# Turning the second batch's tiles on VectorE and through transfers within SBUF

**Profiler page.** One profiled execution on the slowest core, in us unless ns is written; L12 is line 12 of the kernel. 1 busy time (PEld: TensorE's weight loads), 2 busy tenths in 40 slices (PEclk: granted clock), 3 DMA queues, 4 the chain that ended last, 5 costly groups with the idle time before them and its releaser, 6 DMA issues.

```text
span 668.4 us, 10575 instructions; the slowest of 8 cores (665.1 to 668.4 us)
## 1 busy us (share of the span) xinstructions
PE 643.5 (96%) x3280; PEld 306.7 (46%) x3280; DVE 319.9 (48%) x667; ACT 373.9 (56%) x516; POOL 192.2 (29%) x192
## 2 busy tenths in 40 slices
PE   2988999999999999999999999999999999999998
PEld 1544544444444444444445544444444444444443
DVE  5775369862664285447424444671270335126131
ACT  4776745781677188537812444578157618815750
POOL 2158993002400510240034667100330150033001
PEclk9998999999999999999999999999999999999999
DMA  8848999153531544155233000000340050034003
GB/s 245 294 62 119 166 220 165 35 183 103 212 128 64 186 152 166 45 185 182 96 118 134 2 1 1 0 1 1 107 145 1 19 201 33 0 98 155 1 8 120
DMA packets 25270, 69.43 MB, mean 104 GB/s; under 512 B 2688, under 2 KB 7808, under 8 KB 25216
## 3 DMA queue, kind: packets, MB, share of 16 engines
q1 hardware_dynamic: 12384, 43.02, 20.1%
q0 software_dynamic: 12688, 25.69, 16.3%
q10 hardware_dynamic: 144, 0.03, 0.0%
HBM read 61.40 MB, written 16.78 MB: 117 GB/s over the span
## 4 chain that ended last, share of the span: by engine, by line
PE 84%; DVE 9%; issue 3%; DMA 2%; ACT 1%; POOL 0%; DVEq 0%; ACTq 0%; POOLq 0%; SPq 0%
PE s L395 17%; PE s L381 16%; PE q L349 15%; PE s L341 15%; PE s L312 14%; PE s L388 4%; PE s L324 2%; DVE bnout L471 2%; DMA stage<-x 2%; DVE csum L553 1%; PE tb L275 1%; DVE bnout L472 1%; DVE bc L561 1%; ACT xT L702 1%; DVE stage L586 1%
## 5 line engine op out<-in xcount | busy, mean ns | idle before, releaser
L842 ACT ACTIVATE hb<-s,fb1c 128x512 bf16<-128x512 f32 x256 | 172.0, 689 | 101.1 <-PE s L341 100.7
L341 PE MATMUL s<-pT,v1sb 128*128 128x512 bf16 x512 | 148.4, 379 | 0.0
L349 PE MATMUL q<-hb,u2sb 128*128 128x512 bf16 x512 | 148.4, 379 | 0.0
L312 PE MATMUL s<-xT 128*128 128x512 bf16 (+3 forms) x640 | 123.2, 353 | 3.5 <-DVE hb L538 2.0
L968 POOL DMA_DIRECT2D out<-stage x31 | 17.8, 573 | 363.0 <-DVE stage L616 358.1
L395 PE MATMUL s<-w2sb,cf 128*128 128x512 bf16 x512 | 117.0, 379 | 0.0
L381 PE MATMUL s<-w2sb,xT 128*128 128x512 bf16 x512 | 117.0, 379 | 0.0
L616 DVE TENSOR_TENSOR stage<-s,stage 128x512 f32<-128x512 f32 x64 | 42.0, 687 | 125.0 <-PE s L395 125.0
L312 PEld LDWEIGHTS s<-xT 128*128 128x128 bf16 x640 | 60.4, 99 | 62.6 <-issue 7.1
L960 POOL TENSOR_TENSOR stage<-stage,b2b 128x1024 f32<-128x1024 f32 x32 | 76.0, 2378 | 43.7 <-DMA stage<-x 43.5
L886 POOL TENSOR_TENSOR cf<-cf,scaled 128x512 f32<-128x512 f32 (+2 forms) x72 | 77.5, 1094 | 30.0 <-ACT scaled L738 29.4
(11 more groups left out here) (74 smaller groups left out, 463.6 us busy)
## 6 DMA issues: line engine op xcount, KB each, us to landing
stage<-x SPq DMA_DIRECT2D x80, 512.0 KB, 4.4
out<-stage POOLq DMA_DIRECT2D x31, 512.0 KB, 3.3
w2sb<-W POOLq DMA_DIRECT2D x8, 512.0 KB, 23.0
v1sb<-V POOLq DMA_DIRECT2D x4, 512.0 KB, 6.0
u2sb<-U POOLq DMA_DIRECT2D x4, 512.0 KB, 9.3
b2b<-b SPq DMA_DIRECT2D x1, 512.0 KB, 13.0
u1sb<-U POOLq DMA_DIRECT2D x1, 512.0 KB, 7.5
v2sb<-V POOLq DMA_DIRECT2D x1, 512.0 KB, 28.3
```

Of the source, the lines that this page charges most:

```text
L312: ins = e.matmul(sbank[bank][:, 0:w], own[:, dc * 512 + s_ * 128:dc * 512 + (s_ + 1) * 128], other[:, dc * 512:dc * 512 + w], start=(dc == ...
L341: ins = e.matmul(sbank[bank][:, :], v1sb[:, rc * 4096 + fc * 128:rc * 4096 + (fc + 1) * 128], pT[t][:, rc * 512:(rc + 1) * 512], start=(rc ...
L349: ins = e.matmul(qbank[rc][:, :], u2sb[:, fc * 256 + rc * 128:fc * 256 + (rc + 1) * 128], hbf[fc % 4][:, :], start=(fc == 0), stop=(fc == 31))
L842: e.activation(out=hbf[fc % 4][:, :], in_=sbank[bank][:, :], func=AFT.Gelu_apprx_tanh, bias=fb1c[:, fc:fc + 1]).then_inc(s_free[bank], 1)
```

**Timings so far.**

- time, median of 3 runs: 673.39 us (672.52 to 692.23)
- the profiled execution's own time: 669.92 us
- its span, slowest core: 668.4 us (cores: 665.1 to 668.4)
- TensorE matmuls busy: 643.5 us, 96% of the span
- VectorE busy: 319.9 us, 48%
- ScalarE busy: 373.9 us, 56%
- GpSimd busy: 192.2 us, 29%
- TensorE's share of the chain that ended last: 84%
- packets of DMA: 25270, 69.43 MB

**Computes.**

```python
def layer(x):                                   # x [16, 2048, 1024] f32
    xn = layernorm(x)                           # eps 1e-5, no scale or shift
    # attention-like part
    n = xn * rsqrt(max(sum(xn * xn, -1), 1e-12))
    sim = einsum('bnd,bmd->bnm', n, n)          # 2048 x 2048 per sequence
    c = softplus(sum(relu(sim), -1, keepdims=True) @ W1 + b1)   # W1 [1, 1024]
    a = concatenate([xn, c], -1) @ W2           # W2 [2048, 1024]
    # low-rank feed-forward part, rank 256, hidden width 4096
    f = gelu((xn @ U1) @ V1 + fb1, approximate=True) @ U2 @ V2 + b2
    return x + a + f
```

**Change tried.** For batch 1 TensorE's transposes and ScalarE's copies are gone. VectorE normalises a tile into `xntok[0]` and turns it there in blocks of 32x32, in one instruction over 128x1024, into one of two buffers `turned`, which share memory with `scaled`. Each block is then turned in itself, but of the 16 blocks of a 128x128 chunk only the four on the diagonal lie at the partitions where `xT` needs them. SyncE issues 16 transfers within SBUF for each tile, one for each pair of source and destination quarter, each of 32 partitions x 8 chunks x 32 elements of bf16. The two tiles that share a buffer wait for each other's transfers, and batch 1's similarity rows and its `below` steps wait for the transfers too. Batch 0 is turned as before.

```diff
+MOVES = 16
+    turned = [v[:, :].bitcast(BF16) for v in scaled[0:2]]
+    blocks_turned = sem("blocks_turned")
+    x_moved = [sem(f"x_moved{i}") for i in range(2)]
+    def moved_with(i):
+        return 16 * MOVES * (i // 2 + 1)
...
 # sync_program
+        def move(i):
+            e.wait_ge(blocks_turned, i + 1)
+            dst = slot_of(1, i // 4)[:, :].rearrange("p (c f) -> p c f", c=8)
+            src = turned[i % 2][:, :].rearrange("p (c f) -> p c f", c=8)
+            for m in range(4):
+                at = (i % 4) * 128 + 32 * m
+                for q in range(4):
+                    e.dma_start(out=dst[32 * q:32 * q + 32, :, at:at + 32],
+                                in_=src[32 * m:32 * m + 32, :, 32 * q:32 * q + 32]).then_inc(x_moved[i % 2], 16)
...
                 tile_in(1, 4 * g + j, j % 2)
+            for j in range(4):
+                move(4 * g + j)
             for n in range(4 * g + 4, 4 * g + 8):
                 residual(n)
...
 # tensor_program, sims
-                e.wait_ge(tb_free[i % 2], tb_use(b, i))
+                if b == 0:
+                    e.wait_ge(tb_free[i % 2], tb_use(i))
+                else:
+                    e.wait_ge(x_moved[i % 2], moved_with(i))
...
 # tensor_program, out_group
-            if b == 0:
-                transposes(1, 4 * t)
-                transposes(1, 4 * t + 1)
...
-                    if b == 0 and h == 0:
-                        transposes(1, i)
...
 # vector_program, normalise
-            e.wait_ge(tb_full[i % 2], tb_use(1, i - 2) if i >= 2 else tb_use(0, 14 + i))
-            e.tensor_scalar(out=xntok[i % 2][:, :], in0=slots[slot], scalar1=nr[1][:, i:i + 1],
+            if i == 0:
+                e.wait_ge(tb_full[0], tb_use(14))
+            else:
+                e.wait_ge(blocks_turned, i)
+            e.tensor_scalar(out=xntok[0][:, :], in0=slots[slot], scalar1=nr[1][:, i:i + 1],
                             scalar2=biasn[1][:, i:i + 1], op0=MUL, op1=ADD).then_inc(xn_full[1], 1)
+            e.wait_ge(xn_full[1], i + 1)
+            if i < 2:
+                e.wait_ge(tb_full[i], spread_use(0, i))
+            if i >= 2:
+                e.wait_ge(x_moved[i % 2], moved_with(i - 2))
+            e.transpose(out=turned[i % 2], in_=xntok[0][:, :]).then_inc(blocks_turned, 1)
...
 # scalar_program
             if b == 1:
                 e.wait_ge(r_split[1], 4)
+                e.wait_ge(x_moved[0], moved_with(14))
+                e.wait_ge(x_moved[1], moved_with(15))
...
                 if b == 0:
-                    for i in range(4 * t, 4 * t + 4):
-                        transposed(1, i)
                     r_copy(1, t)
```

More of the change, by code:

```diff
@@ L194, in slot_of, with tb_use @@
         return xT[(4 * b + g) % 5]
-    def tb_use(b, i):
-        return 10 * b + i // 2 + 1
+    def tb_use(i):
+        return i // 2 + 1
     def spread_use(b, k):
-        return 10 * b + 8 + k // 2 + 1
+        return 2 * b + 8 + k // 2 + 1
+    def moved_with(i):
+        return 16 * MOVES * (i // 2 + 1)
     def freed_before(e, key):
@@ L268, in tensor_program, with transposes @@
     def tensor_program(e):
-        def transposes(b, i):
+        def transposes(i):
             src, bank = xntok[i % 2], i % 2
-            e.wait_ge(xn_full[b], i + 1)
-            if tb_use(b, i) > 1:
-                e.wait_ge(tb_free[bank], tb_use(b, i) - 1)
+            e.wait_ge(xn_full[0], i + 1)
+            if tb_use(i) > 1:
+                e.wait_ge(tb_free[bank], tb_use(i) - 1)
             for dc in range(DC):
@@ L294, in sims @@
             if b == 0:
-                transposes(0, 0)
+                transposes(0)
             for i in range(16):
@@ L301, in sims @@
                     if i < 15:
-                        transposes(0, i + 1)
-                e.wait_ge(tb_free[i % 2], tb_use(b, i))
+                        transposes(i + 1)
+                if b == 0:
+                    e.wait_ge(tb_free[i % 2], tb_use(i))
+                else:
+                    e.wait_ge(x_moved[i % 2], moved_with(i))
                 own, s_ = slot_of(b, g), i % 4
@@ L697, in scalar_program, with transposed @@
     def scalar_program(e):
-        def transposed(b, i):
+        def transposed(i):
             bank, s_ = i % 2, i % 4
-            e.wait_ge(tb_full[bank], tb_use(b, i))
-            dst = slot_of(b, i // 4)[:, :].rearrange("p (c f) -> p c f", c=8)
+            e.wait_ge(tb_full[bank], tb_use(i))
+            dst = slot_of(0, i // 4)[:, :].rearrange("p (c f) -> p c f", c=8)
             e.copy(dst[:, :, s_ * 128:(s_ + 1) * 128],
@@ L718, in normalise @@
             if i >= 2:
-                e.wait_ge(tb_full[i % 2], tb_use(0, i - 2))
+                e.wait_ge(tb_full[i % 2], tb_use(i - 2))
             e.activation(out=xntok[i % 2][:, :], in_=slots[i % 12], func=AFT.Identity,
@@ L765, in scalar_program @@
         inv_root(2)
-        transposed(0, 0)
+        transposed(0)
         normalise(2)
         inv_root(3)
-        transposed(0, 1)
+        transposed(1)
         normalise(3)
         r_root(0)
-        transposed(0, 2)
+        transposed(2)
         inv_root(4)
         normalise(4)
-        transposed(0, 3)
+        transposed(3)
         inv_root(5)
@@ L778, in scalar_program @@
         normalise(5)
-        transposed(0, 4)
+        transposed(4)
         r_root(1)
@@ L782, in scalar_program @@
         normalise(6)
-        transposed(0, 5)
+        transposed(5)
         inv_root(7)
@@ L786, in scalar_program @@
         r_copy(0, 1)
-        transposed(0, 6)
+        transposed(6)
         r_root(2)
@@ L790, in scalar_program @@
         normalise(8)
-        transposed(0, 7)
+        transposed(7)
         normalise(9)
@@ L795, in scalar_program @@
         below(0, 2)
-        transposed(0, 8)
+        transposed(8)
         below(0, 3)
@@ L801, in scalar_program @@
         normalise(10)
-        transposed(0, 9)
+        transposed(9)
         below(0, 5)
         normalise(11)
-        transposed(0, 10)
+        transposed(10)
         inv_root(10)
@@ L809, in scalar_program @@
         normalise(12)
-        transposed(0, 11)
+        transposed(11)
         inv_root(11)
@@ L815, in scalar_program @@
         normalise(13)
-        transposed(0, 12)
+        transposed(12)
         below(0, 9)
@@ L820, in scalar_program @@
         normalise(14)
-        transposed(0, 13)
+        transposed(13)
         below(0, 11)
         normalise(15)
-        transposed(0, 14)
+        transposed(14)
         gelu_table()
         below(0, 12)
-        transposed(0, 15)
+        transposed(15)
         below(0, 13)
```

**Outcome.** The kernel now needs 12.7% more time.

The changed kernel takes 757.66 us (median, 754.75 to 760.69) beside 673.66 us: the ratio is 1.127, with a 95% interval of 1.124 to 1.130. That is 84 us slower. The forecast was 690 us, with a range up to 735 us; the side was right, the size was not.

A forecast was written before the change was run, and what follows sets the result against it. TensorE was taken to bound the kernel where the change acts. A bank stall of 5.9 us in four groups, 24 us, less 7.1 us of removed turns gives +17 on 673.4: about 690 us, range 665 to 735 us.

The forecast's parts named there:

- its turns are worth 7.1 us in all: TensorE's turns of batch 1's sixteen tiles, 0.445 us each: removing them was taken as the whole gain, 7.1 us.
- VectorE's wait for the moves of the second tile: In each group VectorE turns the fourth tile only after the second is moved, then adds outputs that free TensorE's banks.
- the issue of a move: On SyncE's queue: estimated between 0.33 and 0.65 us per transfer, 0.49 in the middle, 7.8 us a tile.
- The stall at the bank: TensorE wants the first bank at 216.1 us, free at 222.0: 5.9 us in each of four groups, 24 us.
- moves of 1 us: Slower case for SyncE's transfers: moves of 1 us would stall some 20 us a group and give about 740 us.
- with residual loads behind the moves and the last tiles costing little: SyncE's residual loads queued after the moves, and the last tiles, were taken to add little to the +17 us.
- A forecast of 666 us for cheap moves: Faster case: issue in 0.33 us, 32 moves land at about 215, the stall nearly vanishes, 673.4 less 7.1 us.
- The moving of the small packets: The transfers themselves, apart from issue: 16 ns for each small packet, 4.4 us a tile, cheaper than issuing them.

**Why the forecast had the side right and the size wrong.**

**The main cause.** The change is 84 us slower because each group's four turned tiles are carried by 64 transfers that SyncE issues one after the other, 0.611 us each and 0.65 us from one to the next, in the same queue as the loads: 43 to 45 us in each of four groups. Two runs show it. With one transfer a tile in place of 16 (which leaves out that the blocks reach their partitions) and all else kept, the ratio to the kernel before falls from 1.127 to 1.0035; the bytes are the same, the packets added are about a quarter. With four buffers for the turned tiles in place of two, all 256 transfers kept and half of them issued by GpSimd, it is 1.023, where the same kernel with all of them on SyncE has 1.105; here the packets are the same too. Four buffers with all transfers on SyncE, but with the loads put between them, have 1.027. So it is the issue time together with its place ahead of the loads; what the packets cost within the last 2.3 per cent was not told apart.

**What the forecast had right.** TensorE bounds the stretch, its turns are worth 7.1 us in all, and VectorE's wait for the moves of the second tile, before it turns the fourth and frees a bank, turns that into a loss.

**A term that was mis-sized: the issue of a move.** The forecast took 0.49 us, the middle between the 0.33 us of a load and twice that, on the thought that issue goes with the number of runs. It is 0.65 us from one to the next, so 32 moves take 20.9 us and not 15.7. The stall at the bank was put at 5.9 us a group; with 5.2 us more it is 11.1, and the trace has 46.9 / 4 = 11.7. By the forecast's own sum this alone gives 673.4 - 7.1 + 4 * 11.1 = 711 us, still within its range; the rest is the next two points. The reason given for the middle was wrong as well: a transfer of 1024 runs of 256 B is issued in 0.594 us, as quickly as one of 256 runs of 64 B. The moves' patterns have three dimensions where the 0.327 us loads have two, and the loads also come from device memory in rows of 4 KB; which of these makes the difference was not isolated. Another sum of the forecast was off too: moves of 1 us were put at some 20 us of stall a group and 740 us, where its own terms give 5.9 + 16.3 = 22.2 us and 755 us.

**The step that failed: "with residual loads behind the moves and the last tiles costing little".** The loads behind the moves closed a loop. The group's stores wait for residual loads, the next group's loads for those stores, its statistics for the loads, the copy of `q` for the turns behind the statistics, and the next moves too: 44.7 + 15.1 + 23.9 us, 83.7 us a group against 60.9 before. Of the four waits for `q`, 29.1 us, that did not exist before, three, 23.1 us, come by this way. The first, 6.05 us, does not: it begins before any transfer within SBUF has been issued, and belongs to VectorE's turns, which the forecast had put at no cost for `q`. The loop is also why one remedy helps little: four buffers alone removed the waits for a bank and raised those for `q` to 72.2 us (ratio 1.105); loads between the moves alone lowered those for `q` to 12.2 us and left 52.7 us for a bank (1.101); both together gave 1.027.

**A term that was left out: the clock.** Each of these eight waits of TensorE, 6.05 to 12.11 us long, is followed by work at the lower of its two levels: eight matmuls behind it take 3.19 to 3.57 us, 1.89 before. In the window around the first wait of a group (columns: stretch, us, busy of TensorE, its weight loads, VectorE, ScalarE and GpSimd with counts, clock, DMA share, GB/s) the granted clock was 0.53 and around the second 0.50, that is 1.2 GHz for most of it, and 1.00 (2.4 GHz) in between:

```profile
231.00:238.00 7.00, 3.55 (x10) 1.35 (x11) 6.05 (x9) 1.29 (x2) 0.00 (x0) 0.53 0.61 161
238.00:245.00 7.00, 6.77 (x32) 2.86 (x30) 0.57 (x1) 0.00 (x0) 0.00 (x0) 1.00 0.25 24
245.00:252.00 7.00, 0.00 (x0) 0.00 (x0) 1.49 (x2) 0.00 (x0) 0.00 (x0) 0.70 0.26 26
252.00:259.00 7.00, 2.12 (x6) 0.78 (x7) 3.61 (x5) 0.00 (x0) 1.09 (x2) 0.50 0.26 27
```

TensorE's busy time rose by 11.9 us though 7.1 us of work was gone, so slower matmuls cost about 19 us. The sum with the measured terms is 673.4 - 7.1 + 46.9 + 29.1 + 19 = 761 us, beside 757.66.

**The gain itself.** The forecast had VectorE's turns cost TensorE nothing but the wait for moves. With one transfer a tile, so with nearly no issue time, the 7.1 us were given back even so: TensorE then waited 9.3 us for VectorE, which turns a tile in 1.25 us (1.1 was estimated) ahead of the copy of `q` and of the outputs. Of these, 6.5 us come once, in the first group, where 1.3 us of waiting and 1.3 us of transposes stood before; and the granted clock from 130 to 190 us was 0.91 there. A forecast of 666 us for cheap moves was therefore too low: the run with one transfer a tile is 0.35% above the kernel before, not 1% under it.

**What mattered little.** The moving of the small packets: a move landed 1.9 us after its issue (median), and in the windows above with moves and little else the DMA engines' share was 0.25 or 0.26. Over the 10.4 us in which a tile's 16 moves are issued that is 2.6 us, where the forecast had 4.4. (Its own terms, 4096 runs of 16 ns over 16 engines, give 4.1; 4.4 goes with the 4352 packets a tile that the transfers added.) The Trainium skill, Perfetto Trace Analysis, section What "DMA-bound" means, lists the issuing engine's sequencer as a bound of its own, to be seen as a track filled with DMA slices; by that rule, the trace agrees, with 43.33 and 44.66 us of nothing but moves on SyncE. The Trainium skill, Perfetto Trace Analysis, section DMA Optimizations, says that balancing the transfers over the engines that can issue them may help when their issue is the bottleneck; the run with half on GpSimd agrees, 1.105 to 1.023, though with four buffers putting the loads between the moves gave about as much (1.027). The Trainium skill, Perfetto Trace Analysis, section What "DMA-bound" means, has large descriptors as what matters for that bound; here the issue of 1024 runs of 256 B took 0.594 us and that of 256 runs of 64 B 0.611, so between these two the number of transfers counted and not the size of their runs.

**What to carry to other kernels.**

Price a rearrangement by transfers as number of transfers times issue time on its queue, and ask what else stands in that queue: here 42 us of issue a group fitted into a 60 us group on paper, but in a loop with loads, statistics and stores it did not. When an engine waits by two ways for the same slow thing, removing one of them gains little and proves little; remove both, or the slow thing. And work taken off the busiest engine gains only if the engine that takes it does not stand ahead of what the busiest one waits for next.

**What the runs showed of the hardware that was not expected.**

- The issue of a transfer did not grow with its runs: 0.594 us for 1024 runs of 256 B and 0.611 us for 256 runs of 64 B on SyncE, beside 0.327 us for a load of 128 rows. On GpSimd's queue the same move took 0.582 us (16 of them 9.24 us), so the software queue was no slower to issue to.
- Single issues took up to 2.17 us on SyncE (median 0.611), some of them near GpSimd's own transfers or outputs; the cause was not looked for.
- VectorE turned 128x1024 bf16 in 32x32 blocks in 1.245 us, with hardly any spread over 16 of them.
